# A gated cross-attention block on one core: a second buffer for the exponential, its clamp moved to VectorE, and a new written order

## The chip, the cores and the metric

The kernel runs on one core of one Trainium2 chip. The metric is the device time of one execution in microseconds. A core has five engines, each with its own in-order queue: PE (TensorE, matrix products into PSUM), VectorE (DVE in the rows), ScalarE (ACT), POOL (GpSimd) and SP (SyncE, which here only issues transfers). They meet through semaphores alone.

## What is computed

Two batches of 2048 rows of width 512 pass a cross-attention with additive scores over 77 text rows, and then a feed-forward block with fake-quantised activations and weights. What matters here is the first half:

```python
txt_proj = jnp.einsum('btd,de->bte', textual_features, Ws)
feat_proj = jnp.einsum('bfd,de->bfe', features, W)          # features: layer-normed x
h = jnp.tanh(txt_proj[:, None, :, :] + feat_proj[:, :, None, :] + b[None, None, :, :][..., 0, :])
rho = jnp.einsum('bftd,d->bft', h, w[:, 0])
rho = rho + (1.0 - qm)[:, None, :] * NEG
att = jax.nn.softmax(rho, axis=-1)
txt_h = jnp.einsum('bft,btd->bfd', att, textual_features)
...
x = x + jnp.tanh(g_ffn[0]) * _L0_ffn_ref(_layernorm(x, axis=-1), ...)
```

The tanh runs over 2 x 2048 x 77 x 512 elements; that is the bulk of the time.

## The kernel before

**Tiles.** The 512 features lie as four chunks of 128 partitions; a phase is one batch with one chunk, so there are eight phases (0 to 3 for the first batch, 4 to 7 for the second). In a phase `feat` holds the projected rows (128 x 2048 for the first batch; 128 x 1536 for the second, whose last 512 rows are handled by themselves afterwards), and each of the 77 text rows is one tanh with the text's value as a bias per partition (line 741). PE weighs each with the chunk of w and adds it into PSUM banks (line 1400, `score`).

**Groups.** Some of the text rows don't go through ScalarE. Four of them together are a group: with E = exp(2 feat) and constants exp(-2c), the weighted sum of the four tanh is a rational function of E. VectorE makes its denominator by three fused steps and an addition (lines 970, 973, 975, `x_poly`), its reciprocal (980, `x_recip`), and three products with E (992, `x_term`), and PE weighs the four results (terms 0 to 3, the reciprocal being term 0) like four tanh. `GROUPS` says how many groups each phase has. E is made by ScalarE in one exponential per phase (724, `exp_e`), clamped on POOL (625, `clamp_e`) and lies in one buffer; so the exponential of a phase waits for all products of the phase before (`term_ready`). POOL also makes each phase's constants (`tables`, some 52 small operations at line 588) and places the four weight columns of each group (633, `slide`).

**The written order.** `make_plan` sorts all 616 items of both batches (an item is one tanh or one term; items 0 to 307 belong to the first batch) into one list, `PLAN`, by a clock of assumed durations. PE walks it item by item, ScalarE does the tanh among the items in that order, three slots of the ring ahead at most, and VectorE does its side jobs and the operations of groups (`X_OPS`) at given item numbers. The side jobs are: maxima of rows of x (`MAX0_AT`, line 884), statistics and normalisation of the second batch's rows, copies of projected features out of PSUM (835), the quantisation of 15 blocks of weights (`JOB_AT`: 11 gate/up blocks and 4 down blocks, lines 1066 to 1087, each transposed by PE and copied back), mask additions (949) and the softmax pieces of the first batch. An engine doesn't wait at an item number as such; it only keeps the order, and waits at semaphores.

**After that.** The last 512 rows of the second batch are done with VectorE adding the text value (957, 308 times) and ScalarE taking tanh of twelve such pieces at once (747); pieces 0 to 23 may be written as soon as the last term is scored. Then come the softmax, the gates and the feed-forward block.

Of the kernel before, what the change touches and what calls it, by code (L numbers as in the profile page):

```python
# [7 lines left out]
def flamingo_gated_block(nc, x, ctx_in, q_mask, g_xattn, g_ffn, Ws, W, w, b, Wcw, bcw, Wcb, bcb,  # L8
# [12 lines left out]
    P = 128  # L21
# [25 lines left out]
    GROUPS = (3, 4, 4, 2, 4, 4, 4, 1)  # L47
# [5 lines left out]

    def make_plan():
        step, work = (1.91, 1.49), (28.0, 21.5)
        spread, lag, turn = (1.15, 1.08), 2.0, 6.0
        acts, terms, exps, ops = [], [], [], []
        clock, free = 0.0, 8.0
        ends = []
        for ph in range(PHASES):  # L60
            bt = ph // EC
            for t in range(4 * GROUPS[ph], T):
                if len(acts) >= EARLY:
                    clock += step[bt]
                acts.append((bt, clock, ("act", ph, t)))
            if ph % EC == EC - 1:
                ends.append(clock)
        for ph in range(PHASES):
            bt = ph // EC
            if ph == EC:  # L70
                free = max(free, ends[0] + 4.0 - turn)
            exps.append((free, ph))
            free += turn
            for j in range(GROUPS[ph]):
                one = work[bt] * spread[bt]
                ops.append((free, "poly", GROUP0[ph] + j))
                ops.append((free + 0.29 * one, "recip", GROUP0[ph] + j))
                for m in range(4):
                    done = free + (0.76 + 0.08 * m) * one
                    if m:  # L80
                        ops.append((done - 0.08 * one, m, GROUP0[ph] + j))
                    at = min(done + lag, ends[bt] - 0.01 * (4 * (GROUPS[ph] - j) - m))
                    if bt:
                        at = max(at, ends[0] + 0.01 * (4 * j + m + 1))
                    terms.append((bt, at, ("term", GROUP0[ph] + j, m)))
                free += one
        items = sorted(acts + terms, key=lambda a: a[:2])
        times = [at for _, at, _ in items]

        def key(at):  # L90
            return next((p for p, when in enumerate(times) if when >= at), len(times) - 1)

        return [what for _, _, what in items], {key(at): ph for at, ph in exps}, [(key(at), k, g) for at, k, g in ops]

    PLAN, EXP_E_AT, X_OPS = make_plan()
    assert len(PLAN) == LAST and all(k[0] == "act" for k in PLAN[:EARLY]) and len(EXP_E_AT) == PHASES
    ACT_NO, POS, FIRST_ACT, ACTS_TO = {}, {}, {}, [0] * (PHASES + 1)
    OPENS = {}
    for p, what in enumerate(PLAN):
        if what[0] == "act":  # L100
            _, ph, t = what
            FIRST_ACT.setdefault(ph, p)
            if p >= EARLY:
                ACT_NO[p] = len(ACT_NO)
            ACTS_TO[ph + 1] = len(ACT_NO)
            OPENS.setdefault((ph // EC, t // 32), p)
        else:
            _, g, m = what
            POS[g, m] = p
            OPENS.setdefault((next(ph for ph in range(PHASES) if GROUP0[ph + 1] > g) // EC, 0), p)  # L110
    ACT_AT = {a: p for p, a in ACT_NO.items()}
    NACT = len(ACT_NO)
    PHASE_OF = [ph for ph in range(PHASES) for _ in range(GROUPS[ph])]
    UNITS = []
# [4 lines left out]
    assert all(p < POS[g, 0 if k in ("poly", "recip") else k] for p, k, g in X_OPS)  # L119
# [11 lines left out]
    with stack:  # L131
# [13 lines left out]
        E = ring[:, 8 * S:9 * S]  # L145
# [41 lines left out]

        ident = sb("ident", [P, P])
# [7 lines left out]
        cpair = sb("cpair", [P, 2, GMAX, 2])  # L196
        coef = sb("coef", [P, 2, 4, GMAX])
        wterm = aux[:, 7040:7040 + 32 * GMAX].rearrange("p (s m g i) -> p s m g i", s=2, m=4, g=GMAX)
# [4 lines left out]
        wsum = sb("wsum", [P, EC])  # L203
        mask_last = sb("mask_last", [P, 1], i32)
# [99 lines left out]
        term_ready = sem("term_ready")  # L304
# [101 lines left out]
        FEAT_COPY_AT = {}  # L406
        for at, (f, k) in FEAT_AT.items():
            if k == EC - 1:
                ph = FEATS[f][0] * EC + FEATS[f][1] if f < len(FEATS) - 2 else PHASES
                FEAT_COPY_AT.setdefault(max(later(at), FIRST_ACT.get(ph - 1, 0) + 2), []).append((f, ph))  # L410

# [5 lines left out]
        JOB_AT = (59, 75, 91, 107, 123, 179, 204, 229, 262, 276, 290, 400, 430, 460, 490)  # L417
# [15 lines left out]
        MSTD_AT, SD_AT = 520, 530  # L433
# [8 lines left out]
        def _(sp):  # L442
# [45 lines left out]
            sp.wait_ge(xn_transposed, TILES)  # L488
            def transpose_in(n):
# [59 lines left out]
        def _(pool):  # L549
# [34 lines left out]
            def tables(ph):  # L584
                bt, e, s = ph // EC, ph % EC, ph % 2
# [6 lines left out]
                pool.wait_ge(ctab_ready, 1 if e == 0 else 2)  # L592
                if ph >= 2:
                    pool.wait_ge(term_ready, 3 * GROUP0[ph - 1])
                    pool.wait_ge(slide_ready, GROUP0[ph - 1])
                c = ctab[:, e, bt, :].rearrange("p (g q i) -> p g q i", q=2, i=2)
                w = wterm[:, s, :, :, :].rearrange("p m g (q i) -> p m g q i", q=2)
                sm, pr, co = cpair[:, 0, :, :], cpair[:, 1, :, :], coef[:, s, :, :]
                tt(sm, c[:, :, :, 0], c[:, :, :, 1], ALU.add)
                tt(pr, c[:, :, :, 0], c[:, :, :, 1], ALU.mult)  # L600
                tt(co[:, 3, :], sm[:, :, 0], sm[:, :, 1], ALU.add)
                tt(co[:, 0, :], pr[:, :, 0], pr[:, :, 1], ALU.mult)
                tt(co[:, 2, :], sm[:, :, 0], sm[:, :, 1], ALU.mult)
# [12 lines left out]
                for q in range(2):  # L616
                    for i in range(2):
                        tt(w[:, 0, :, q, i], co[:, 0, :], bcast[:, 0:GMAX], ALU.mult)
# [961 lines left out]
```

## Time and profile before

| | us |
|---|---|
| Median of 3 runs (1360.99 to 1362.38) | 1361.13 |
| The profiled execution, its own time | 1363.93 |
| Its span, first to last instruction | 1362.1 |
| Busy in the span: PE / VectorE / ScalarE / POOL | 1138.7 / 1173.4 / 1184.6 / 165.2 |
| Mean granted clock of TensorE | 0.97 |

The rows come from one profiled execution and its span; the time that counts is the median of runs. Busy shares are averages over stages that differ, so each stage is read by itself: the start to 49 us, the first batch to 568, the second to 972, its last quarter to 1100, and the feed-forward block.

### The profile page before, as it was taken

What the parts mean: (1) busy time and instruction counts of PE and PEld (TensorE: products, weight loads), DVE (VectorE), ACT (ScalarE), POOL (GpSimd) and SP (SyncE); (2) the same over time, 40 slices, a digit from 0 to 9 for tenths busy, and PEclk for the clock granted to TensorE, in tenths of its full rate; (3) what the DMA queues carried; (4) which work ended last, traced back from release to release, by engine and by line L of the source; (5) the groups of instructions that cost most, each with busy time, mean ns of one, the idle gap of its engine ahead of it and who ended that gap; (6) DMA issues with size and microseconds to landing.
All of it is one profiled execution on the core that took longest, in us unless ns stands there. A gap on an engine that the chain in (4) does not pass through costs nothing.

```text
span 1362.1 us, 17603 instructions
## 1 busy us (share of the span) xinstructions
PE 1138.7 (84%) x7053; PEld 341.5 (25%) x7053; DVE 1173.4 (86%) x1318; ACT 1184.6 (87%) x788; POOL 165.2 (12%) x353
## 2 busy tenths in 40 slices
PE   7898688687877787799898798897666689999998
PEld 5221111111211121122121121121111145444443
DVE  7999999997999799399999899862499958888777
ACT  5999999899999699999989889999999966555695
POOL 4402400302040320102103102010000000000000
PEclk9999999998999899899999999999898899999999
DMA  6000011100111001000000100000000005623196
GB/s 226 1 1 16 31 47 54 55 16 0 39 47 40 16 16 37 1 0 1 0 22 23 45 0 1 0 1 1 0 1 0 1 5 148 220 76 93 55 337 236
DMA packets 45110, 65.16 MB, mean 48 GB/s; under 512 B 19003, under 2 KB 21067, under 8 KB 45029
## 3 DMA queue, kind: packets, MB, share of 16 engines
q1 hardware_dynamic: 44128, 63.72, 14.5%
q8 instruction: 55, 0.90, 0.3%
q10 hardware_dynamic: 197, 0.32, 0.1%
q14 instruction: 26, 0.21, 0.0%
q0 software_dynamic: 704, 0.01, 0.0%
HBM read 46.20 MB, written 14.16 MB: 44 GB/s over the span
## 4 chain that ended last, share of the span: by engine, by line
ACT 32%; DVE 28%; PE 28%; issue 10%; POOL 1%; DMA 0%; ACTq 0%; DVEq 0%; POOLq 0%
ACT big L741 21%; PE ps L1532 11%; DVE big L980 9%; ACT big L747 9%; PE ps L1400 6%; PE ps L1549 6%; DVE big L992 5%; DVE big L973 4%; PE ps L1311 3%; DVE big L970 2%; DVE wsc L1066 1%; DVE bn L871 1%; DVE big L835 1%; PE ps L1372 1%; DVE big L975 1%
## 5 line engine op out<-in xcount | busy, mean ns | idle before, releaser
L741 ACT ACTIVATE big<-big,atxt 128x1536 f32<-128x1536 f32 (+1 forms) x503 | 849.8, 1772 | 41.9 <-PE ps L1400 40.9
L1400 PE MATMUL ps<-big,wslide 128*32 128x512 f32 x3584 | 536.8, 614 | 142.5 <-ACT big L741 139.4
L980 DVE RECIPROCAL big<-big 128x2048 f32<-128x2048 f32 (+1 forms) x26 | 295.0, 11345 | 0.2
L1400 PEld LDWEIGHTS ps<-big,wslide 128*32 128x32 f32 x3584 | 94.3, 110 | 528.6 <-ACT big L741 438.0
L957 DVE TENSOR_SCALAR big<-big,atxt 128x512 f32<-128x512 f32 x308 | 123.5, 479 | 53.4 <-PE ps L1400 51.1
L992 DVE TENSOR_TENSOR big<-big 128x2048 f32<-128x2048 f32 (+1 forms) x78 | 157.5, 2020 | 1.3
L1532 PE MATMUL ps<-aux,wgu 128*128 128x512 bf16 x680 | 146.9, 379 | 0.0
L1311 PE MATMUL ps<-big,aux 128*128 128x512 f32 x256 | 142.2, 645 | 1.5 <-ACT big L658 1.2
L1400 PE MATMUL ps<-big,xflat 128*32 128x512 f32 x728 | 115.4, 633 | 23.1 <-DVE big L992 13.0
L747 ACT ACTIVATE big<-big 128x6144 f32<-128x6144 f32 (+1 forms) x27 | 134.5, 5057 | 0.0
L1372 PE MATMUL ps<-big,wslide 128*32 128x512 f32 x616 | 91.1, 705 | 41.7 <-ACT big L747 41.7
L792 ACT ACTIVATE aux<-ps,xflat 128x512 f32<-128x512 f32 x88 | 60.4, 688 | 68.8 <-PE ps L1532 65.0
L973 DVE SCALAR_TENSOR_TENSOR big<-big,coef 128x2048 f32<-128x2048 f32 (+1 forms) x52 | 108.4, 2085 | 1.8
L1532 PEld LDWEIGHTS ps<-aux,wgu 128*128 128x128 bf16 x680 | 66.5, 98 | 80.0
L625 POOL TENSOR_SCALAR big<-big 128x2048 f32<-128x2048 f32 (+1 forms) x8 | 50.0, 6250 | 297.7 <-ACT big L724 297.7
L1255 DVE SCALAR_TENSOR_TENSOR big<-ps,xflat,aux 128x512 f32<-128x512 f32 x88 | 66.0, 750 | 17.7 <-PE ps L1532 13.4
L970 DVE SCALAR_TENSOR_TENSOR big<-big,coef 128x2048 f32<-128x2048 f32 (+1 forms) x26 | 54.2, 2085 | 31.1 <-POOL big L625 31.1
L1549 PE MATMUL ps<-wd,wgu 128*128 128x512 bf16 x352 | 76.1, 379 | 0.0
L1311 PEld LDWEIGHTS ps<-big,aux 128*128 128x128 f32 x256 | 39.5, 190 | 101.9 <-issue 99.2
L1258 DVE TENSOR_REDUCE xflat<-big 128x1 f32<-128x512 f32 x88 | 60.4, 687 | 3.0
L633 POOL COPY xflat<-aux 128x16 f32<-128x16 f32 x26 | 11.2, 447 | 348.4 <-PE ps L1400 348.4
L803 ACT ACTIVATE big<-big,gmax 128x1408 int16<-128x1408 f32 x32 | 46.2, 1454 | 3.5 <-DVE gmax L1218 3.5
(196 smaller groups left out, 774.3 us busy)
## 6 DMA issues: line engine op xcount, KB each, us to landing
aux<-in_x_dram SPq DMA_DIRECT2D x96, 256.0 KB, 2.8
out_dram<-aux SPq DMA_DIRECT2D x32, 256.0 KB, 3.6
hidden_spill<-big SPq DMA_DIRECT2D x6, 768.0 KB, 4.1
big<-hidden_spill SPq DMA_DIRECT2D x6, 768.0 KB, 8.2
wgu<-in_x_dram SPq DMA_DIRECT2D x11, 256.0 KB, 7.5
aux<-in_L_ffn_w_gate_dram SPq DMA_DIRECT2D x11, 256.0 KB, 2.6
aux<-in_L_ffn_w_up_dram SPq DMA_DIRECT2D x11, 256.0 KB, 2.9
aux<-in_L_ffn_w_down_dram SPq DMA_DIRECT2D x4, 704.0 KB, 4.0
```

The lines of the kernel that those rows point to most:

```text
L741: nc.scalar.activation(slot(a)[:, 0:WIDTH[bt]], feat[:, ph % 2, 0:WIDTH[bt]], ACT.Tanh, bias=atxt[:, e, bt * T + t:bt * T + t + 1]).then_i ...
L747: nc.scalar.activation(unit, unit, ACT.Tanh).then_inc(tanh_done, 1)
L957: v.tensor_scalar(ring[:, place(p)], feat[:, home, col:col + 512], atxt[:, e, T + t:T + t + 1], None, ALU.add).then_inc(sums_ready, 1)
L970: v.scalar_tensor_tensor(d, e, co[3], e, ALU.add, ALU.mult).then_inc(poly_step, 1)
L973: v.scalar_tensor_tensor(d, d, co[k], e, ALU.add, ALU.mult).then_inc(poly_step, 1)
L980: v.reciprocal(d, d).then_inc(recip_ready, 1)
L992: v.tensor_tensor(terms[m - 1][:, 0:width], src[:, 0:width], E[:, 0:width], ALU.mult).then_inc(term_ready, 1)
L1311: last = mm(bank(FB[n % 2]), w_sb[:, k, e * P:(e + 1) * P], xnT[:, k, part * 512:(part + 1) * 512], start=(k == 0), stop=(k == EC - 1), sk ...
L1372: last = mm(bank(LB)[32 * j:32 * j + 32, :], wslide[:, e, 31 - g:63 - g], ring[:, place(p)], start=(e == 0 and g == 0), stop=True, skip_gr ...
L1400: last = mm(bank(k)[32 * part:32 * part + 32, :], rows, piece[:, part * 512:(part + 1) * 512], start=opens, stop=True, skip_group_check=True)
L1532: last = mm(bank(3 * g + m % 3), wgu8[:, 2 * k + g, i * P:(i + 1) * P], xqT[:, rb % 2, k, :], start=(k == 0), stop=(k == EC - 1))
L1549: last = mm(bank(n % 6), hq[:, q % 2, i, j * P:(j + 1) * P], wd[:, i, :], start=(i == 0), stop=(i == IC - 1))
```

## The change

- **Groups:** 26 as before, but 12 instead of 13 in the first batch and 14 instead of 13 in the second.
- **E has two homes** in turn: the old place in the ring, and for phases 1 and 3 the tail of the buffer where rows of x were kept (`late`), for phases 5 and 7 the buffer of the second batch's rows. The exponential waits for the products of the phase before the last; that of phase 1 waits for the maxima of the rows that lay there (`first_done`), that of phase 5 for the end of the normalisation.
- **The clamp** of E moves from POOL to VectorE, ahead of each phase's first polynomial.
- **The tables** of constants are made in three goes on POOL (phase 0; phases 1 to 3; phases 4 to 7) and kept for all phases; the first go can start earlier, as its exponential stands earlier on ScalarE.
- **The order:** a new `make_plan` counts the side jobs; the exponentials get fixed item numbers (worked through: 13, 57, 134, 197, 300, 375, 432, 509). The last terms of groups 2, 11 and 25 become items 80, 280 and 606. `MAX0_AT` moves from items 9 to 12 to items 30 to 60, five weight jobs move behind item 308.
- **Other moves:** the spread of the gate columns goes from VectorE to POOL at the start; the mask additions are fewer; the copy of the down scales moves behind item 616; SP waits for the last product before it loads the rows for the feed-forward block.
- `POOLED` is false for every group, so all products stay on VectorE, and the code for products on POOL (`pooled_terms`) issues nothing.

```diff
-    GROUPS = (3, 4, 4, 2, 4, 4, 4, 1)
+    GROUPS = (3, 3, 3, 3, 4, 3, 4, 3)
...
+    POOLED = [False] * NG
+    POOLED_TO = [sum(POOLED[:g]) for g in range(NG + 1)]
+    TAILS_TO = [g - POOLED_TO[g] for g in range(NG + 1)]
...
-        E = ring[:, 8 * S:9 * S]
...
+        E_HOME = [ring[:, 8 * S:9 * S], late[:, 0:S]] * 2 + [ring[:, 8 * S:9 * S], aux[:, 2048:4096]] * 2
+        coef = aux[:, 7040:7040 + PHASES * 4 * GMAX].rearrange("p (s m g) -> p s m g", s=PHASES, m=4)
+        wterm = aux[:, 7168:7168 + PHASES * 16 * GMAX].rearrange("p (s m g i) -> p s m g i", s=PHASES, m=4, g=GMAX)
...
-        MAX0_AT = {EARLY + i // 4: [j for j in range(BT) if j // 4 == i // 4] for i in range(BT)}
-        TEXT_AT = {10 + 14 * (e - 1): e for e in range(1, EC)}
+        MAX0_AT = {30 + 2 * i: i for i in range(BT)}
+        TEXT_AT = {10 + 6 * (e - 1): e for e in range(1, EC)}
...
-        CTAB_AT = 55
-        SPREAD_AT, CROW_AT, MASK_AT = 13, 27, 10
+        CTAB_AT = 34
+        CROW_AT, MASK_AT = 27, 10
...
-        JOB_AT = (59, 75, 91, 107, 123, 179, 204, 229, 262, 276, 290, 400, 430, 460, 490)
+        JOB_AT = (50, 66, 100, 125, 268, 286, 396, 412, 428, 444, 460, 474, 488, 502, 516)
...
-        MSTD_AT, SD_AT = 520, 530
+        MSTD_AT, SD_AT, SCOL_AT = 520, 536, LAST + 4
+
+        EXP_E_AT = {13: 0}
+        for ph in range(1, PHASES):
+            fed = max(at for at, (n, k) in FEAT_AT.items() if n == feats_for(ph) - 1)
+            EXP_E_AT[later(fed) + 8] = ph
+        EXP_P = {ph: p for p, ph in EXP_E_AT.items()}
+
+        def make_plan():
+            step, exp_e, clamp = (1.91, 1.49), (1.9, 1.5), (1.25, 1.0)
+            poly, recip, prod, pooled = (8.4, 6.5), (12.9, 9.75), (2.25, 1.75), (5.7, 4.4)
+            lag, clock, free, pool_free = 2.5, 0.0, 8.0, 0.0
...
+            tables = ((MAX0_AT, 0.62), (BIAS_AT, 0.35), (STATS_AT, 0.62), (NORM_AT, 0.48), (MAX1_AT, 0.62), (COPY_AT, 0.63),
+                      ({later(at): n for at, (n, k) in FEAT_AT.items() if k == EC - 1}, 0.63), (CHAIN_AT, 1.6),
+                      (QUANT_AT, 0.95), (WCOPY_AT, 0.7), (RHO_AT, 0.7), (SHIFT_AT, 1.1), (SUMS_AT, 3.4))
+            chores = sorted((when(p), cost) for table, cost in tables for p in table if EARLY <= p < LAST)
...
+                ops.append((run(poly[bt] + (clamp[bt] if first else 0.0)), "poly", g))
+                if bt and ends[0] - recip[bt] - 1.0 < free < ends[0] + 3.5:
...
+                    free = max(free, ends[0] + 3.5)
+                ops.append((run(recip[bt]), "recip", g))
...
+            sp.wait_ge(tail_ready, 2 * TAILS_TO[NG])
...
+            nc.gpsimd.tensor_copy(wcb_bc, cwcol.unsqueeze(3).to_broadcast([P, 2, EC, P])).then_inc(wc_spread, 1)
...
-            def clamp_e(ph):
-                cols = E[:, 0:WIDTH[ph // EC]]
-                pool.wait_ge(e_raw, ph + 1)
-                nc.gpsimd.tensor_scalar(cols, cols, math.exp(-2 * LIMIT), math.exp(2 * LIMIT), ALU.max, ALU.min)\
-                  .then_inc(e_ready, 1)
...
-            for ph in range(PHASES):
-                tables(ph)
-                clamp_e(ph)
-                for g in range(GROUP0[ph], GROUP0[ph + 1]):
-                    slide(g)
-                if ph == 0:
-                    for e in range(1, EC):
-                        clamp_text(e)
+            tables(0, 0, 1)
+            slide(0)
+            slide(1)
+            for e in range(1, EC):
+                clamp_text(e)
+            for g in range(NG):
...
+                if g == 0:
+                    tables(0, 1, EC)
+                if g == 1:
+                    tables(1, 0, EC)
+                if g + 2 < NG:
+                    slide(g + 2)
...
             early_tanh(0, 0, FIRST)
+            c_table(0, 1)
             copy_feat_first(1)
...
             def exp_e(ph):
                 width = WIDTH[ph // EC]
                 act.wait_ge(feat_ready, feats_for(ph))
-                if ph:
-                    act.wait_ge(term_ready, 3 * GROUP0[ph])
-                else:
+                if ph == 0:
                     act.wait_ge(scored, EARLY)
-                nc.scalar.activation(E[:, 0:width], feat[:, ph % 2, 0:width], ACT.Exp, scale=2.0).then_inc(e_raw, 1)
...
+                if ph == 1:
+                    act.wait_ge(first_done, 1)
+                if ph == 5:
+                    act.wait_ge(max_ready, BT)
+                    act.wait_ge(xn_transposed, TILES)
+                if ph >= 2:
+                    tails_done(act, GROUP0[ph - 1] - 1)
+                nc.scalar.activation(E_HOME[ph][:, 0:width], feat[:, ph % 2, 0:width], ACT.Exp, scale=2.0)\
+                  .then_inc(e_raw, 1)
...
+                e, d = E_HOME[ph][:, 0:width], poly[g % 2][:, 0:width]
+                if g == GROUP0[ph]:
+                    dve.wait_ge(e_raw, ph + 1)
+                    v.tensor_scalar(e, e, math.exp(-2 * LIMIT), math.exp(2 * LIMIT), ALU.max, ALU.min).then_inc(e_ready, 1)
...
                 if p in MAX0_AT:
-                    for i in MAX0_AT[p]:
-                        row_max(x_first(i), i)
+                    i = MAX0_AT[p]
+                    last = row_max(x_first(i), i)
+                    if i == BT - 1:
+                        last.then_inc(first_done, 1)
...
-                if p == later(SD_AT + BEHIND):
+                if p == SCOL_AT:
                     dve.wait_ge(sd_transposed, 1)
+                    dve.wait_ge(slide_ready, NG)
                     v.tensor_copy(scol, bank(TB[0])).then_inc(scol_ready, 1)
```

## Rows read from the trace of the kernel before

**Rows 1.** Windows of the stages: stretch, length, busy us (instructions) of each engine
```profile
49.00:568.00 519.00, 404.95 (x2742) 94.46 (x2737) 475.84 (x335) 483.29 (x256) 103.69 (x198) 0.96 0.09 27
568.00:972.00 404.00, 354.18 (x1995) 76.62 (x1989) 331.37 (x208) 379.48 (x261) 46.76 (x119) 0.99 0.02 8
972.00:1100.00 128.00, 85.91 (x581) 20.03 (x582) 123.98 (x307) 128.00 (x30) 0.00 (x0) 0.88 0.00 1
```

**Rows 2.** Groups by form, ScalarE's tanh: xcount | busy, mean ns | idle before
```profile
L741 ACT ACTIVATE big<-big,atxt 128x2048 f32<-128x2048 f32 x247 | 470.8, 1989 | 23.7 <-PE ps L1400 23.6
L741 ACT ACTIVATE big<-big,atxt 128x1536 f32<-128x1536 f32 x256 | 379.1, 1563 | 18.2 <-PE ps L1400 17.4
```

**Rows 3.** Timeline of ScalarE: start, us, line, operation, xcount [idle before]
```profile
462.37 1.91 ACT L724 ACTIVATE big<-big 128x2048 f32<-128x2048 f32 x1 [9.82 <-DVE big L992]
472.94 60.78 ACT L741 ACTIVATE big<-big,atxt 128x2048 f32<-128x2048 f32 x32 [1.09 <-PE ps L1400]
777.78 1.48 ACT L724 ACTIVATE big<-big 128x1536 f32<-128x1536 f32 x1 [6.30 <-DVE big L992]
893.27 79.26 ACT L741 ACTIVATE big<-big,atxt 128x1536 f32<-128x1536 f32 x54 [1.33 <-PE ps L1400]
```

**Rows 4.** Waits: who waited for whom: us in total, times, longest
```profile
DVE big L970 <- POOL big L625: 31.1, 4, 9.2
ACT big L724 <- DVE big L992: 18.3, 3, 9.8
```

**Rows 5.** Timelines of POOL and VectorE around 163 us
```profile
162.64 7.27 POOL L625 TENSOR_SCALAR big<-big 128x2048 f32<-128x2048 f32 x1 [17.91 <-ACT big L724]
162.89 7.04 DVE L835 TENSOR_SCALAR sgu<-wsc 128x2 f32<-128x2 f32 x1
```

**Rows 6.** Groups by form, VectorE, first then second batch: a group's operations
```profile
L980 DVE RECIPROCAL big<-big 128x2048 f32<-128x2048 f32 x13 | 168.3, 12943 | 0.0
L992 DVE TENSOR_TENSOR big<-big 128x2048 f32<-128x2048 f32 x39 | 89.1, 2285 | 0.4
L973 DVE SCALAR_TENSOR_TENSOR big<-big,coef 128x2048 f32<-128x2048 f32 x26 | 61.2, 2352 | 0.9
L975 DVE TENSOR_SCALAR big<-big,coef 128x2048 f32<-128x2048 f32 x13 | 16.7, 1287 | 0.5
L980 DVE RECIPROCAL big<-big 128x1536 f32<-128x1536 f32 x13 | 126.7, 9746 | 0.2
L992 DVE TENSOR_TENSOR big<-big 128x1536 f32<-128x1536 f32 x39 | 68.4, 1755 | 0.9
L973 DVE SCALAR_TENSOR_TENSOR big<-big,coef 128x1536 f32<-128x1536 f32 x26 | 47.3, 1819 | 0.9
```

**Rows 7.** Timeline of VectorE: first and last of one weight job's six rows
```profile
134.91 1.21 DVE L1066 TENSOR_REDUCE wsc<-aux 128x2 f32<-128x1024 f32 x1
138.09 0.17 DVE L835 TENSOR_SCALAR sgu<-wsc 128x2 f32<-128x2 f32 x1
```

**Rows 8.** Timelines of VectorE and ScalarE where the written order begins
```profile
44.14 2.46 DVE L884 TENSOR_REDUCE mxn<-wgu 128x1 f32<-128x512 f32 x4
47.93 7.17 DVE L949 TENSOR_SCALAR negm<-negm,wsum 12x1 f32<-12x1 f32 x32
55.13 4.24 DVE L884 TENSOR_REDUCE mxn<-wgu 128x1 f32<-128x512 f32 x7
62.26 4.54 DVE L1103 COPY aux<-cols 128x1024 f32<-128x1024 f32 x1
48.88 7.67 ACT L741 ACTIVATE big<-big,atxt 128x2048 f32<-128x2048 f32 x4
56.45 1.90 ACT L724 ACTIVATE big<-big 128x2048 f32<-128x2048 f32 x1
```

**Rows 9.** Timeline of VectorE at the end of the second batch
```profile
919.44 9.60 DVE L957 TENSOR_SCALAR big<-big,atxt 128x512 f32<-128x512 f32 x24 [6.41 <-PE ps L1400]
973.70 2.47 DVE L957 TENSOR_SCALAR big<-big,atxt 128x512 f32<-128x512 f32 x6 [44.66 <-PE ps L1400]
```

More of the change, by code:

```diff
@@ L52, in flamingo_gated_block @@
     T0 = 4 * GROUPS[0]
[L54 to L59, printed above, removed]
-        for ph in range(PHASES):
[L61 to L106, printed above, removed]
-        else:
-            _, g, m = what
-            POS[g, m] = p
-            OPENS.setdefault((next(ph for ph in range(PHASES) if GROUP0[ph + 1] > g) // EC, 0), p)
@@ new lines, in flamingo_gated_block @@
+        PLAN, X_OPS = make_plan()
+        assert len(PLAN) == LAST and all(k[0] == "act" for k in PLAN[:EARLY])
+        ACT_NO, POS, FIRST_ACT, ACTS_TO = {}, {}, {}, [0] * (PHASES + 1)
+        OPENS = {}
+        for p, what in enumerate(PLAN):
+            if what[0] == "act":
+                _, ph, t = what
+                FIRST_ACT.setdefault(ph, p)
+                if p >= EARLY:
+                    ACT_NO[p] = len(ACT_NO)
+                ACTS_TO[ph + 1] = len(ACT_NO)
+                OPENS.setdefault((ph // EC, t // 32), p)
+            else:
+                _, g, m = what
+                POS[g, m] = p
+                OPENS.setdefault((PHASE_OF[g] // EC, 0), p)
@@ new lines, in flamingo_gated_block, with tails_done @@
+        ACT_AT = {a: p for p, a in ACT_NO.items()}
+        NACT = len(ACT_NO)
+        assert all(p < POS[g, 0 if k in ("poly", "recip") else k] for p, k, g in X_OPS)
+        FEAT_COPY_AT = {}
+        for at, (f, k) in FEAT_AT.items():
+            if k == EC - 1:
+                ph = FEATS[f][0] * EC + FEATS[f][1] if f < len(FEATS) - 2 else PHASES
+                FEAT_COPY_AT.setdefault(max(later(at), FIRST_ACT.get(ph - 1, 0) + 2), []).append((f, ph))
+        def tails_done(eng, g):
+            if POOLED[g]:
+                eng.wait_ge(pooled_ready, 2 * POOLED_TO[g + 1])
+            else:
+                eng.wait_ge(tail_ready, 2 * TAILS_TO[g + 1])
@@ new lines, in tables @@
+                for q in range(2):
+                    tt(sm[:, :, :, q], c[:, :, :, q, 0], c[:, :, :, q, 1], ALU.add)
+                    tt(pr[:, :, :, q], c[:, :, :, q, 0], c[:, :, :, q, 1], ALU.mult)
+                tt(co[:, :, 3, :], sm[:, :, :, 0], sm[:, :, :, 1], ALU.add)
+                tt(co[:, :, 0, :], pr[:, :, :, 0], pr[:, :, :, 1], ALU.mult)
+                tt(co[:, :, 2, :], sm[:, :, :, 0], sm[:, :, :, 1], ALU.mult)
+                tt(co[:, :, 2, :], co[:, :, 2, :], pr[:, :, :, 0], ALU.add)
@@ L943, in masks @@
                 last.then_inc(masks_step, 1)
-                for ph in range(PHASES):
-                    dve.wait_ge(masks_step, ph + 1)
+                n = 1
+                for ph, size in enumerate(GROUPS):
+                    same = [other for other in range(ph - ph % EC, ph) if GROUPS[other] == size]
+                    col = wsum[:, ph % EC:ph % EC + 1]
+                    if same:
+                        ins = v.tensor_tensor(wsum_to[:, ph:ph + 1], wsum_to[:, same[-1]:same[-1] + 1], col, ALU.add)
+                    else:
+                        ins = v.tensor_scalar(wsum_to[:, ph:ph + 1], col, 1.0, None, ALU.mult)
+                    ins.then_inc(masks_step, 1)
+                    n += 1
+                    dve.wait_ge(masks_step, n)
+                    if size in GROUPS[ph + 1:ph - ph % EC + EC]:
+                        continue
                     for part in range(Q4):
-                        rows = slice(32 * part, 32 * part + 4 * GROUPS[ph])
+                        rows = slice(32 * part, 32 * part + 4 * size)
                         shifted_mask = negm[rows, 0, ph // EC:ph // EC + 1]
-                        last = v.tensor_scalar(shifted_mask, shifted_mask, wsum[rows, ph % EC:ph % EC + 1], None, ALU.add)
+                        last = v.tensor_scalar(shifted_mask, shifted_mask, wsum_to[rows, ph:ph + 1], None, ALU.add)
                     last.then_inc(masks_step, 1)
+                    n += 1
+                    dve.wait_ge(masks_step, n)
             dve.wait_ge(consts_ready, 2)
```

187 lines of the change are left out of this document (123 added, 64 removed).

## The prediction

> **What bounds the kernel now.** I read the stages first, as windows over the span [rows 1]: columns are the stretch, its length, and the busy time of PE, PE's weight loads, VectorE, ScalarE and POOL. The work is in three of them: the first batch (49 to 568), the second batch (568 to 972) and the last quarter of it in its other layout (972 to 1100). What stands before 49 and after 1100 is not edited, save for some small work put into the start. In the first batch ScalarE is busy 483.3 of 519 us and VectorE 475.8, in the second 379.5 and 331.4 of 404.
>
> Busy shares don't say which of the two is the bound; ScalarE's rows do. It has 247 wide and 256 narrow tanh, and the idle time before them is 23.7 and 18.2 us, released by PE's scoring [rows 2]. When nothing holds it, a tanh comes every 60.78/32 = 1.899 us (wide) and 79.26/54 = 1.468 us (narrow) [rows 3]. So the first batch needs 247 x 1.899 + 4 exponentials of 1.9 + one of 1.5 = 478 us of its 519: 41 us are lost. The second needs 256 x 1.468 + 3 x 1.48 = 380 of 404: 24 us are lost. ScalarE would be the bound, and something holds it up for 65 us.
>
> What holds it up is VectorE. In three of eight phases the exponential waited on ScalarE until the last product of the phase before had left the only E buffer, 18.3 us together [rows 4], 9.82 and 6.30 of it in two places [rows 3]. After that VectorE in its turn waited 31.1 us for POOL's clamp of E [rows 4]. The clamp does more harm: a scale move of two columns that began 0.25 us after a clamp took 7.04 us and ended with it [rows 5]. VectorE so falls behind the written order, PE stands at a product that is not there, and ScalarE, three slots later, stands too.
>
> **The change, part by part.** *Groups.* A group replaces four tanh by 3 fused steps, an addition, a reciprocal and 3 products: 3 x 2.35 + 1.29 + 12.94 + 3 x 2.29 = 28.1 us wide, 3 x 1.82 + 1.0 + 9.75 + 3 x 1.76 = 21.5 us narrow [rows 6] (1.0 is 1.29 x 3/4, an estimate). The number stays 26, but the first batch has 12 instead of 13, the second 14. ScalarE: +4 x 1.899 = +7.6 us and -4 x 1.468 = -5.9 us, +1.7 in sum. VectorE: -28.1 and +21.5.
>
> *Weight jobs.* Of eleven gate/up jobs five move to the second batch. One lasts from 134.91 to 138.26, 3.3 us [rows 7], and its copy from PSUM some 0.6 (an estimate, half of the job's 1.21 us reduction): 3.9, so -19.5 and +19.5 us on VectorE. Their loads move along on SP's queue, each behind the quantisation of the job before; that is 14 items or more, over 14 x 1.468 = 20 us ahead, so I cost them at nothing. PE's transposes move too, into its idle time: PE is busy 354 of 404 us there [rows 1].
>
> *Clamp.* Eight clamps of 128x2048 or 128x1536 go to VectorE, at the price of the one-input addition of the same shape: 4 x 1.29 + 4 x 1.0 = 9.2 us [rows 6]. POOL's price was 31.1 us of waits and 7 of the stretched move. The Trainium skill speaks against this step: Perfetto Trace Analysis, section Optimizing Scalar/DVE Operations, says that work may be offloaded from a saturated VectorE, even to GPSIMD, though the shared read port may spoil it. By the rule's first half the step would cost those 9.2 us; here the row bears out its second half.
>
> *Spread and masks.* The spread of the gate columns on VectorE stood for 4.54 us under a clamp [rows 8]; it goes to POOL's start, where I cost it between 0 and 4 us and take 1, since VectorE's short one-input operations of the start can be held by it as the move of [rows 5] was. The mask additions fall from 32 to 20.
>
> *Second E buffer.* The exponential of phase 2 and later waits for the phase before the last, whose products are 43 items old or more: 18.3 us of waits go. With E early and clamped on VectorE's own queue, the 31.1 go too.
>
> *VectorE's balance.* First batch: 475.8 - 28.1 - 19.5 - 4.5 - 7 + 5.2 = 422 us, against 486 for ScalarE (251 x 1.899 + 9.1). It is no longer near the bound. Second batch: 331.4 + 21.5 + 19.5 + 3 = 375, against 252 x 1.468 + 4.4 = 374. There they are level; that is the weak point.
>
> *A new wait.* The second buffer of phase 1 lies where rows of x were kept, so its exponential waits until VectorE has taken their 16 row maxima. The exponential stands at item 57 of ScalarE's queue (last feature step of phase 1 at 46, + 3, + 8); the last maximum stands at item 60 of VectorE's, behind group 2's polynomial at item 59. I add both queues up. VectorE enters its loop at 44.1, with the maxima gone from there [rows 8]; nine small mask operations (1.4 between two rows) and 20 of 7.17/32 = 0.22 take it to 50.0. ScalarE starts its loop at 48.9, does four tanh and the exponential and ends it at 58.4 [rows 8]. From 58.4 VectorE has, in order: a clamp 1.3, three polynomials 25.1, two reciprocals 25.9, six products 13.7, 16 maxima at 4.24/7 = 0.6, one weight job's 3.3, four feature copies (0.6, an estimate like the maxima) and some 1.5 of short ones: 82.8, to 141. ScalarE reaches item 57 after 42 tanh, 48.9 + 79.8 + 2 = 131. So it stands 10 us, and behind it all tanh of its queue; PE and then nobody else waits. Back-to-back starts lie some 0.05 to 0.1 us closer than durations sum, so I take 9.5.
>
> *What is late next.* First batch: 486 + 9.5 + 4 for short waits (after the stop VectorE is ahead by what ScalarE lost) = 499, against 519: -20. Second batch: the 6.30 goes, and 24 - 6.3 = 17.5 of PE-released idle I leave, since VectorE is as loaded as before: 374 + 17.5 = 392, against 404: -12. The last stage: VectorE has 24 additions (9.6 us) laid out before it, and then stood 44.7 us [rows 9]. By the new order the last product is item 606 of 616, nine or so tanh before the end, 13 us, so the 9.6 still fit; if not, ScalarE waits at most half of them, 5. The tables made once on POOL are used from group 3, over 60 us after they start. I cost them at nothing; their cover is phase 0's reciprocals, and if it fails PE waits at group 3.
>
> **Sum.** -20 - 12 + 1 = -31 us: span 1362.1 to 1331, the profiled execution's own 1363.93 to 1333. The median of the runs shown, 1361.13, lies 2.8 under that execution: 1330.
>
> **Rivals.** (a) No wait at the exponential of phase 1, if VectorE is 10 us quicker in phase 0 than added up: 1320.5. Against it: all its terms but the copies are rows. (b) VectorE sets the end of the second batch. For: 375 against 374. Then that batch keeps its 404: 1342. It decides once VectorE idles over 404 - 375 = 29 us there. Against: before, of 72.6 idle, 51 were the tail [rows 9] and most of the rest POOL's clamps. (c) The short waits of the second batch vanish, as the order now counts side jobs: -17.5, 1312.5. (d) Slower: the nine weight jobs of the second batch, four before, hold VectorE at PE's transposes, whose places in PE's order follow tanh; each stop puts off products, for which PE then stands. To lose 31 and 3 more, the batch must last 426, VectorE idle 51 us, over 5 for each job. Nothing of that size stands in the idle time before. (e) The change gives nothing: ScalarE's floor goes up by 1.7 us and waits take other names: 1361 to 1363. For it speaks that ScalarE was at 93% already.
>
> **How the numbers follow.** Forecast (1324 to 1338) 0.61; (a) 0.08; (b) 0.17, 1338 to 1346; (c) 0.07; (d) 0.04; (e) 0.03. The range leaves out the outer part of (b) and (c), and (d), (e): 1317 to 1343. About 0.2% (2.7 us) is what a measurement of this kernel can tell from no change: faster 0.94, same 0.02, slower 0.04.
>
> **What would show it.** In the profile after: ScalarE's exponentials without idle before them, save that of phase 1 with 8 to 11 us released by a row maximum; no POOL instruction over 128x1536; VectorE busy about 420 us in the first batch and idle before its end; wide tanh x251 with under 6 us of idle; the second batch some 392 us long with 12 to 20 us of idle before narrow tanh; the last stage 128 us. Wrong, if VectorE is idle before products in the first batch, if the polynomial waits for POOL's tables, or if the additions of the last stage begin after the last tanh of the second batch.

## The result and the profile after

| | before | after |
|---|---|---|
| Median, 4 runs each | 1361.06 (1359.68 to 1362.38) | 1331.34 (1329.76 to 1332.13) |
| The profiled execution, its own time | 1363.93 | 1332.13 |
| Its span | 1362.1 | 1330.1 |
| Busy in the span: PE / VectorE / ScalarE / POOL | 1138.7 / 1173.4 / 1184.6 / 165.2 | 1124.9 / 1157.8 / 1183.2 / 72.4 |

The ratio is 0.978 (95% interval 0.9763 to 0.9797): 30 us less. 1330 was forecast, with 1317 to 1343 as the range.

The windows of the changed kernel's two batches first, cut where they begin and end; columns are the stretch, its length, and the busy time with the count of instructions of PE, its weight loads, VectorE, ScalarE and POOL, then the granted clock.

```profile
49.70:546.40 496.70, 393.00 (x2688) 89.59 (x2688) 427.82 (x273) 484.84 (x260) 40.74 (x94) 0.97 0.08 23
546.40:940.10 393.70, 356.53 (x2046) 81.14 (x2046) 364.47 (x257) 377.54 (x261) 5.26 (x12) 0.99 0.05 15
```

The stage after them is ScalarE's long tanh; its first and last rows, before and then after:

```profile
972.43 10.52 ACT L747 ACTIVATE big<-big 128x6144 f32<-128x6144 f32 x2
1067.66 40.20 ACT L747 ACTIVATE big<-big 128x6144 f32<-128x6144 f32 x9
```

```profile
940.08 10.53 ACT L820 ACTIVATE big<-big 128x6144 f32<-128x6144 f32 x2
1051.24 24.57 ACT L820 ACTIVATE big<-big 128x6144 f32<-128x6144 f32 x6 [0.20 <-DVE big L1043]
```

Beside [rows 1], cut at the same places of the program (48.9, 568.5, 972.4 before): the first batch is 496.7 instead of 519.6 us, the second 393.7 instead of 403.9. That is -22.9 and -10.2. The stage of long tanh takes 135.7 us (940.08 to 1075.81) instead of 135.4 (972.43 to 1107.86). The 128 us of [rows 1] are the length of a cut inside it and say nothing of its end. The start is 0.8 longer, and the span 32.0 shorter. VectorE has 428 us of work in the first batch instead of 476.

Groups by form, ScalarE's tanh (count | busy, mean ns | idle before them, who ended it), which answer [rows 2]:

```profile
L814 ACT ACTIVATE big<-big,atxt 128x2048 f32<-128x2048 f32 x251 | 476.5, 1988 | 2.9 <-PE ps L1501 2.7
L814 ACT ACTIVATE big<-big,atxt 128x1536 f32<-128x1536 f32 x252 | 372.6, 1563 | 16.2 <-PE ps L1501 15.7
```

The idle time before wide tanh has gone from 23.7 to 2.9 us; that before narrow tanh has hardly moved, 18.2 to 16.2. The waits (who for whom: us, times, longest) and ScalarE's timeline, beside [rows 3, 4]:

```profile
ACT wd L797 <- DVE mxn L957: 9.0, 1, 9.0
ACT big L814 <- PE ps L1501: 18.4, 20, 1.4
DVE big L1053 <- ACT big L797: 23.4, 2, 19.2
```

```profile
142.24 1.91 ACT L797 ACTIVATE wd<-big 128x2048 f32<-128x2048 f32 x1 [9.01 <-DVE mxn L957]
144.05 119.35 ACT L814 ACTIVATE big<-big,atxt 128x2048 f32<-128x2048 f32 x63
```

The 18.3 us of exponentials that waited for products, and VectorE's 31.1 us for POOL, are in no row any more. One stop is new: the exponential of phase 1 stood 9.01 us for the last maximum of the rows that lie in its buffer. VectorE's timeline shows that maximum, and the clamp in its new place:

```profile
59.22 1.23 DVE L1053 TENSOR_SCALAR big<-big 128x2048 f32<-128x2048 f32 x1 [4.16 <-ACT big L797]
141.47 0.68 DVE L957 TENSOR_REDUCE mxn<-wd 128x1 f32<-128x512 f32 x1
```

The clamp takes 1.23 us, where POOL needed 7.27 [rows 5].

### The profile page after: what moved, and what is told of

The parts are those of the page before. It is cut to its first block and busy times, and to the rows that moved or that the text cites. A ratio compares the mean times of both kernels' runs of the same rounds, so it can differ in the third digit from the quotient of the medians.

```text
span 1330.1 us, 17407 instructions
## 1 busy us (share of the span) xinstructions
PE 1124.9 (85%) x7031; PEld 339.9 (26%) x7053; DVE 1157.8 (87%) x1313; ACT 1183.2 (89%) x788; POOL 72.4 (5%) x182
## 5 line engine op out<-in xcount | busy, mean ns | idle before, releaser
L814 ACT ACTIVATE big<-big,atxt 128x2048 f32<-128x2048 f32 (+1 forms) x503 | 849.0, 1775 | 19.0 <-PE ps L1501 18.4
L1069 DVE RECIPROCAL big<-big 128x1536 f32<-128x1536 f32 (+1 forms) x26 | 291.7, 11220 | 0.2
L1501 PEld LDWEIGHTS ps<-big,wslide 128*32 128x32 f32 x3592 | 94.7, 109 | 524.9 <-ACT big L814 437.2
L1501 PE MATMUL ps<-big,xflat 128*32 128x512 f32 x720 | 109.8, 602 | 1.3 <-DVE big L1069 1.3
L1062 DVE SCALAR_TENSOR_TENSOR big<-big,aux 128x1536 f32<-128x1536 f32 (+1 forms) x40 | 79.2, 1979 | 1.4
L1087 DVE TENSOR_TENSOR big<-big 128x1536 f32<-128x1536 f32 (+1 forms) x28 | 55.5, 1983 | 1.7
L1469 PEld LDWEIGHTS ps<-big,wslide 128*32 128x32 f32 x616 | 20.4, 121 | 106.7 <-ACT big L820 60.1
L1651 PEld LDWEIGHTS ps<-wd,wgu 128*128 128x128 bf16 x352 | 34.4, 98 | 41.3
```

Of the source, the lines that this page charges most:

```text
L814: nc.scalar.activation(slot(a)[:, 0:WIDTH[bt]], feat[:, ph % 2, 0:WIDTH[bt]], ACT.Tanh, bias=atxt[:, e, bt * T + t:bt * T + t + 1]).then_i ...
L1062: v.scalar_tensor_tensor(d, d, co[k], e, ALU.add, ALU.mult).then_inc(poly_step, 1)
L1069: v.reciprocal(d, d).then_inc(recip_ready, 1)
L1469: last = mm(bank(LB)[32 * j:32 * j + 32, :], wslide[:, e, 31 - g:63 - g], ring[:, place(p)], start=(e == 0 and g == 0), stop=True, skip_gr ...
L1501: last = mm(bank(k)[32 * part:32 * part + 32, :], rows, piece[:, part * 512:(part + 1) * 512], start=opens, stop=True, skip_group_check=True)
L1651: last = mm(bank(n % 6), hq[:, q % 2, i, j * P:(j + 1) * P], wd[:, i, :], start=(i == 0), stop=(i == IC - 1))
```

## The experiments

Each is a version of the kernel before or after with the change that its heading names; "..." marks what a cut leaves out, and all compute the whole output. Ratios, and gains on the kernel before, are against runs of that kernel beside each experiment (medians 1361.4 to 1362.3 us).

**1. The stop at phase 1 taken away.** The exponential goes from item 57 to item 70, past the maxima.

```diff
-            EXP_E_AT[later(fed) + 8] = ph
+            EXP_E_AT[later(fed) + 8 if ph > 1 else 70] = ph
```

> The changed kernel, with the exponential of phase 1 at item 70 in place of 57, so that it comes behind the last row maximum (item 60). If ScalarE is the bound and its 9.0 us stop at item 57 is lost for good, the time falls by 9, from 1331 to 1322. If VectorE sets the pace (rival), the stop only gave VectorE time that it then needs: the 9 us come back as waits before tanh and the time stays at 1328 to 1332.

1322.07 us (1321.42 to 1322.70), ratio 0.9712 (0.9698 to 0.9727). No exponential waits, and the idle time of tanh is as it was:

```profile
L814 ACT ACTIVATE big<-big,atxt 128x2048 f32<-128x2048 f32 x251 | 476.5, 1989 | 2.9 <-PE ps L1501 2.7
L814 ACT ACTIVATE big<-big,atxt 128x1536 f32<-128x1536 f32 x252 | 372.5, 1564 | 16.1 <-PE ps L1501 15.7
```

The stop cost its full 9 us: nothing behind it made good what ScalarE lost.

**2. One more group in the first batch**, on top of 1: 27 groups.

```diff
-    GROUPS = (3, 3, 3, 3, 4, 3, 4, 3)
+    GROUPS = (3, 4, 3, 3, 4, 3, 4, 3)
```

> As the one before, and with 4 groups in place of 3 in phase 1: 13 groups in the first batch, 27 in all. VectorE was busy 430 of 500 us of the first batch after the change; a group costs it 28.1 us and takes 4 x 1.90 = 7.6 us from ScalarE. ScalarE the bound: 1331 - 9 - 7.6 = 1314.5. VectorE the bound (458 of some 483 us): waits before tanh as in the kernel before, 1320 or more.

1314.07 us (1313.15 to 1314.57), ratio 0.9653 (0.9639 to 0.9667): 8.0 us less than experiment 1, for four tanh of 1.9 us. In the first batch VectorE has room for 28 us more: the idle time before wide tanh is 2.7 us.

**3. One buffer again**, in the new order. Each exponential waits for all products of the phase before and stands at a later item.

```diff
-        E_HOME = [ring[:, 8 * S:9 * S], late[:, 0:S]] * 2 + [ring[:, 8 * S:9 * S], aux[:, 2048:4096]] * 2
+        E_HOME = [ring[:, 8 * S:9 * S]] * 8
...
-        for ph in range(1, PHASES):
-            fed = max(at for at, (n, k) in FEAT_AT.items() if n == feats_for(ph) - 1)
-            EXP_E_AT[later(fed) + 8] = ph
+        EXP_E_AT.update({at: ph for ph, at in enumerate((79, 151, 217, 300, 393, 465, 550), 1)})
...
-                if ph >= 2:
-                    tails_done(act, GROUP0[ph - 1] - 1)
+                if ph:
+                    tails_done(act, GROUP0[ph] - 1)
```

> The changed kernel with one buffer for E: every exponential waits for the last product of the phase before, and stands behind it in the order (items 79, 151, 217, 300, 393, 465, 550); the clamp stays on VectorE. The wait for the row maxima goes too, as the second home isn't used: -9. If the second buffer is worth what the exponentials waited before (18.3 us), the time is 1331 - 9 + 18 = 1340. If those waits came from VectorE's lateness and not from the one buffer (the two edits remove the same wait), only VectorE's own stop at each phase is left, some 3 us each beside its slack: 1324 to 1327.

1332.93 us (1331.78 to 1333.23), ratio 0.9789 (0.9773 to 0.9806), between the two. It has no stop at phase 1, so it is to be compared with experiment 1: the second buffer is worth 1332.9 - 1322.1 = 10.9 us in the new order, not 18.3. Waits of exponentials and of VectorE, and the group of the last stage's long tanh:

```profile
ACT big L790 <- DVE big L1080: 5.7, 2, 5.4
DVE big L1046 <- ACT big L790: 34.5, 8, 16.9
L813 ACT ACTIVATE big<-big 128x6144 f32<-128x6144 f32 x25 | 131.4, 5316 | 2.4 <-DVE big L1036 2.3
```

Only 5.7 us are exponentials that stood, nearly all of it at phase 7. VectorE stands 34.5 us for the exponentials, and at the end of the second batch it is late: the long tanh after it, which has 0.2 us of idle time after the change, waits 2.3 for its additions. With the idle time before narrow tanh (17.7 us instead of 16.1) these make 5.7 + 2.1 + 1.6 = 9.4 of the 10.9. In the first batch, one buffer costs nothing that a row shows (2.7 us of idle before wide tanh); in the second VectorE has no such room.

**4. The clamp alone**, on VectorE in the kernel before; one buffer, the old order.

```diff
-                clamp_e(ph)
...
+                if g == GROUP0[ph]:
+                    dve.wait_ge(e_raw, ph + 1)
+                    v.tensor_scalar(e, e, math.exp(-2 * LIMIT), math.exp(2 * LIMIT), ALU.max, ALU.min).then_inc(e_ready, 1)
```

> The kernel before with one part alone: the clamp of E on VectorE, one buffer and the old order kept. VectorE wins 31.1 us of waits for POOL and some 15 us of stretched one-input operations, and pays 9.2. If the two edits remove the same wait, adding up the queues gives 1361 - 17 = 1344. If the buffer is what counts, the exponentials still wait their 18.3 and the gain is under 8: 1353 or more.

1347.90 us (1346.66 to 1350.44), ratio 0.9905 (0.989 to 0.9919): 13.5 us less, between the two numbers expected. The exponentials still wait 16.9 us; the idle time before wide tanh falls from 23.7 to 12.8.

```profile
ACT big L717 <- DVE big L988: 16.9, 3, 9.8
L734 ACT ACTIVATE big<-big,atxt 128x2048 f32<-128x2048 f32 x247 | 470.4, 1989 | 12.8 <-PE ps L1396 12.6
```

**5. The second buffer alone**, clamp on POOL, old order with the exponentials 14 us earlier in the planner. The lines that give E its two homes, and the waits that guard what lies there, are left out of this cut and the next.

```diff
-            exps.append((free, ph))
+            exps.append((free - 14.0 if ph else free, ph))
...
-                if ph:
-                    act.wait_ge(term_ready, 3 * GROUP0[ph])
+                if ph >= 2:
+                    act.wait_ge(term_ready, 3 * GROUP0[ph - 1])
```

> The kernel before with the other part alone: two homes for E, each exponential some 14 us earlier in the old order, the clamp still on POOL. If the two edits remove the same wait (VectorE without a clamped E between two phases), this one alone must give at least what the clamp alone gave (13.5 us): adding up the queues gives 1361 - 25, and VectorE's one-input operations that a clamp still stretches take some 7 to 10 of it back: 1340 to 1346. If the clamp on POOL is the real loss, it stays, and the gain is under 8: 1353 or more.

1338.57 us (1337.78 to 1339.50), ratio 0.9827 (0.9812 to 0.9841): 23.2 us less, a little more than expected. No exponential waits for a product. POOL still clamps 128x2048 in 7.08 us, but the polynomial no longer stands for it: E is ready before VectorE comes to it. The idle time before wide tanh stays higher than in experiment 4:

```profile
L748 ACT ACTIVATE big<-big,atxt 128x2048 f32<-128x2048 f32 x247 | 470.9, 1989 | 17.9 <-PE ps L1410 17.6
```

**6. Both, in the old order.**

```diff
-            exps.append((free, ph))
+            exps.append((free - 14.0 if ph else free, ph))
...
-                clamp_e(ph)
...
-                if ph:
-                    act.wait_ge(term_ready, 3 * GROUP0[ph])
+                if ph >= 2:
+                    act.wait_ge(term_ready, 3 * GROUP0[ph - 1])
...
+                    v.tensor_scalar(e, e, math.exp(-2 * LIMIT), math.exp(2 * LIMIT), ALU.max, ALU.min).then_inc(e_ready, 1)
```

> The kernel before with both parts, two homes for E and the clamp on VectorE, and the old order, groups and weight jobs kept. The buffer alone gave 23.2 us, the clamp alone 13.5. If they add up, 1361.5 - 37 = 1325. If they are substitutes, the pair gives what the better one gives, and adding up the queues has it at 22 us: 1337 to 1341; what the changed kernel has beyond that is then the order's.

1341.08 us (1339.95 to 1341.65), ratio 0.9843 (0.9827 to 0.9859): 21.0 us less. So 13.5 and 23.2 do not add up; the pair gives no more than the buffer alone. Once E has two homes, the clamp's move to VectorE gains nothing in the old order. The groups by form:

```profile
L741 ACT ACTIVATE big<-big,atxt 128x2048 f32<-128x2048 f32 x247 | 471.0, 1991 | 18.2 <-PE ps L1406 18.1
L741 ACT ACTIVATE big<-big,atxt 128x1536 f32<-128x1536 f32 x256 | 379.3, 1564 | 17.6 <-PE ps L1406 16.9
```

The rest, 1341.1 to 1331.3 with the new stop and to 1322.1 without it, comes with the rest of the edit: the order, the groups, the jobs and the smaller moves (tables, spread, masks). Most of it lies before wide tanh, 18.2 us here and 2.9 after. PE's own waits in the first batch say how: first the longest of this kernel's (49 to 545), then of the change (49 to 540).

```profile
PE ps L1406 <- ACT big L741: 84.6, 109, 2.6
PE ps L1406 <- DVE big L995: 9.7, 8, 2.5
PE ps L1406 <- DVE big L983: 4.3, 2, 2.5
```

```profile
PE ps L1501 <- ACT big L814: 100.1, 118, 11.8
```

In the old order PE stands 14.0 us for products and reciprocals that are not there at their item (in the kernel before 10.2 + 9.6 = 19.8 us). In the new order it never does in the first batch. What does this, the order or the relief of VectorE, is the question of the next three, and of experiment 2 once more.

**7. The jobs back** (five weight jobs more in the first batch), **8. the groups back** (13 and 13), and **9. the jobs back without the stop** of phase 1.

```diff
-        JOB_AT = (50, 66, 100, 125, 268, 286, 396, 412, 428, 444, 460, 474, 488, 502, 516)
+        JOB_AT = (59, 75, 91, 107, 123, 179, 204, 229, 262, 276, 290, 400, 430, 460, 490)
```

```diff
-    GROUPS = (3, 3, 3, 3, 4, 3, 4, 3)
+    GROUPS = (3, 4, 4, 2, 4, 4, 4, 1)
```

> The changed kernel with the old places of the weight jobs: five of them are again in the first batch. VectorE there 428 + 19.5 = 447 of 497 us, still with room: 1330 to 1333, no change. If relieving VectorE in the first batch is what brought the gain (rival), 10 us or more of it go: 1341 or more.

> The changed kernel with the old counts of groups (3, 4, 4, 2, 4, 4, 4, 1), 13 in each batch. ScalarE loses 7.6 us of tanh in the first batch and gets 5.9 in the second: 1331.3 - 1.7 = 1329.6. VectorE in the first batch 428 + 28 = 456 of 489, with room. If the shift of a group to the second batch brought part of the gain (rival), waits before tanh return in the first batch: 1335 or more.

> The change with its exponential of phase 1 at item 70 (the 9.0 us stop gone) and the old places of the weight jobs, so five more of them, 19.5 us on VectorE, in the first batch. With the stop gone VectorE has 9 us less time to get ahead in the first batch, so this is the harder test of whether moving the jobs away was needed. If ScalarE alone is the bound: first batch as without the jobs, 487.3 us long with 428 + 19.5 = 448 us of VectorE in it, and the time stays at that of the change without its stop, 1320 to 1324. If the relief of VectorE carried part of the gain: idle time before wide tanh rises from 2.9 us to above 8, and the time is 1328 or more.

Jobs back: 1330.65 us (1330.32 to 1331.72), ratio 0.977 (0.9755 to 0.9784). Groups back: 1329.92 (1329.55 to 1330.64), ratio 0.9763 (0.9747 to 0.978). Jobs back without the stop: 1323.21 (1321.50 to 1323.77), ratio 0.9707 (0.9691 to 0.9722), against 0.9712 for experiment 1. None of them differs from its neighbour by more than the runs scatter (the old groups were to bring 1.7 us by ScalarE's rows, and brought 1.4); the idle time before wide tanh is 2.5, 2.7 and 3.3 us. In the last of them VectorE has 445 us of work in 487 of the first batch, and it is still no bound:

```profile
49.70:537.00 487.30, 393.69 (x2728) 91.86 (x2725) 444.95 (x312) 483.98 (x258) 53.03 (x94) 0.98 0.09 29
```

So neither relief carries the gain by itself; the order does, or either relief in place of the other. There is no run with both taken back: the new planner then places some operations behind the items that need them. The trace of experiment 2 speaks for the order. First batch of experiment 6, then of experiment 2 with the longest of PE's waits in it:

```profile
49.00:545.00 496.00, 396.57 (x2724) 93.31 (x2728) 467.83 (x336) 477.84 (x256) 72.88 (x193) 0.98 0.09 29
```

```profile
49.70:529.40 479.70, 390.77 (x2692) 89.41 (x2688) 455.90 (x284) 477.02 (x254) 45.77 (x95) 0.98 0.08 24
PE ps L1501 <- ACT big L814: 88.7, 117, 2.6
```

VectorE is busy for 94.3% of the stretch in experiment 6 and for 95.0% in experiment 2. In the first PE stands 14.0 us for its products and reciprocals, in the second never. So a lighter VectorE is not what removes these waits. That leaves where its work stands in the order; of the smaller moves no row shows a price, and in experiment 6 no other engine waits for POOL. Which of the order's edits counts (side jobs in its clock, the exponentials at fixed items, the maxima later) stays open.

**10. The clamp back on POOL**, all else as after.

> The changed kernel with the clamp of E back on POOL, two homes and the new order kept. If the edits are substitutes, E is clamped long before VectorE wants it: only phase 0 waits (7.1 in place of 1.3, which makes the wait at the exponential of phase 1 some 5 us longer), and in the second batch, where VectorE has no room, one-input operations stretched by a clamp cost up to 5 us each: 1336 to 1345. If clamp and buffer add up as the prediction wrote them (31 and 7 us for the clamp), 1360.

1339.38 us (1338.70 to 1339.54), ratio 0.9832 (0.9817 to 0.9846): 8.0 us more. The waits and the narrow tanh:

```profile
ACT wd L807 <- DVE mxn L967: 13.5, 1, 13.5
DVE big L1066 <- POOL big L687: 36.0, 2, 24.7
L824 ACT ACTIVATE big<-big,atxt 128x1536 f32<-128x1536 f32 x252 | 372.8, 1563 | 19.6 <-PE ps L1508 19.1
```

The stop of phase 1 is 13.5 us instead of 9.0, as the first clamp holds VectorE up ahead of the maxima, and the idle time before narrow tanh is 3.4 us longer: 4.5 + 3.4 of the 8.0. Most of the 36 us for which VectorE waited for POOL is idle time that VectorE has anyway here: after, it stands 23.4 us at the same place for the exponential itself.

**11. One group less in the second batch**, and **12. the feature steps moved**, both on top of experiment 2. They ask what the 16 us before narrow tanh are. PE's timeline of the changed kernel shows the place: line 1501 scores (six matmuls are one item; `wslide` is a tanh, `xflat` a product or a reciprocal), line 1408 is a feature step, a quarter of the projection of 512 rows, which PE takes in at every second item.

```profile
591.47 1.06 PE L1501 MATMUL ps<-big,xflat 128*32 128x512 f32 x6
592.36 1.03 PE L1501 MATMUL ps<-big,wslide 128*32 128x512 f32 x6
593.32 1.12 PE L1408 MATMUL ps<-big,aux 128*128 128x512 f32 x2
594.38 1.06 PE L1501 MATMUL ps<-big,xflat 128*32 128x512 f32 x6
```

```profile
593.45 1.57 ACT L814 ACTIVATE big<-big,atxt 128x1536 f32<-128x1536 f32 x1 [1.16 <-PE ps L1501]
596.35 4.51 ACT L814 ACTIVATE big<-big,atxt 128x1536 f32<-128x1536 f32 x3 [1.33 <-PE ps L1501]
```

From product to product PE takes 594.38 - 591.47 = 2.91 us, and one tanh is scored in it; ScalarE's starts lie 2.90 us apart, where alone they would lie 1.468 apart. PE stands for nobody here: it is the bound for a few items.

```diff
-    GROUPS = (3, 4, 3, 3, 4, 3, 4, 3)
+    GROUPS = (3, 4, 3, 3, 4, 3, 3, 3)
```

```diff
+        STEPS_2 = (314, 316, 327, 330, 333, 337, 341, 343, 349, 350, 353, 354, 356, 359, 362, 364,
+                   387, 391, 394, 397, 399, 401, 403, 405, 413, 416, 419, 421,
+                   464, 467, 469, 472, 474, 477, 486, 488, 492, 495, 496, 498, 536, 539, 541, 555, 557, 558, 559, 567)
+        second = sorted(at for at in FEAT_AT if at >= PER_B)
+        FEAT_AT.update(dict(zip(STEPS_2, [FEAT_AT.pop(at) for at in second])))
```

> 27 groups become 26: the kernel with the exponential of phase 1 at item 70 and thirteen groups in the first batch, which gave 1314.1 us, loses one of its fourteen groups of the second batch. That takes 21.5 us off VectorE there (363 busy of 393 before) and gives ScalarE four narrow tanh, 4 x 1.468 = 5.9 us. If the 16.1 us of idle time before narrow tanh come from VectorE's load (so the prediction put it, and its rival b): that idle time falls by 5 us or more, and the time is 1315 or less. If they come from PE's pace (a feature step, a product and a tanh's scoring in a row take 2.9 us of PE for one tanh of 1.468): the idle time stays within 15 to 17.5, and the time is 1319 to 1321.

> The same kernel (1314.1 us) with its 48 feature steps of the second batch laid out by hand at other items of PE's order, away from the runs of products; nothing is added or left out, and VectorE's work is the same. If PE's pace beside products makes the 16.1 us of idle time before narrow tanh, most of the stops of 1.0 to 1.4 us go: idle 6 to 9 us, time 1304 to 1308. If VectorE's load or order makes them: idle 15 us or more, time 1313 to 1315.

One group less: 1321.18 us (1320.85 to 1321.81), ratio 0.9694 (0.9677 to 0.9711), 7.1 us more than experiment 2, where four tanh more cost 5.9. VectorE was relieved of 21.5 us, and the idle time did not fall:

```profile
L814 ACT ACTIVATE big<-big,atxt 128x1536 f32<-128x1536 f32 x256 | 378.4, 1562 | 16.7 <-PE ps L1501 16.4
```

Steps moved: 1303.94 us (1303.68 to 1304.20), ratio 0.9568 (0.9553 to 0.9582), 10.1 us less than experiment 2, with 48 steps of PE at other items. What hangs on their places moved along: six of VectorE's twelve copies of the features stand one to six items earlier, and the planner moved two terms and two products of one group by a few items. No work was added or taken away:

```profile
L819 ACT ACTIVATE big<-big,atxt 128x1536 f32<-128x1536 f32 x252 | 372.7, 1563 | 5.5 <-PE ps L1506 4.7
```

The idle time falls from 16.1 to 5.5 us. Two thirds of it were PE's pace where feature steps lie among products. This version takes 58 us less than the kernel before and 27 less than the change.

## Why the prediction was right

The time and the stages came out as worked out: first batch -22.9 us against -20, second -10.2 against -12, start +0.8 against +1, the last stage 0.3 us longer where no change was forecast. In some of these terms the size held without its reason, as shown below. Step by step:

- **What bounds the kernel:** right for the first batch, where ScalarE set the time in experiments 1 and 2. In the second it is PE for a few items at a time (experiment 12). Four wide tanh more or less are worth 7.6 us by their rows and 8.0 by experiment 2.
- **The new wait:** right, and almost to size: 9.01 us against 9.5 by adding up both queues. The last maximum ended at 142.15 (forecast: 141), and ScalarE reached its exponential at 133.2 (forecast: 131). Experiment 1 shows that all of it is lost time: without the stop the kernel takes what rival (a) put without a wait, 1322.1 us against 1320.5.
- **Prices:** the clamp 1.23 us against 1.29; VectorE's first batch 427.8 us against 422, its second 364.5 against 375. The first difference and half of the second are phase 4's clamp and first polynomial: 7.4 us of them now fall into the first batch, 1.8 before. No row has VectorE or PE waiting for POOL's tables.
- **The start:** the size was right and the reason wrong. POOL's spread cost nothing that a row shows; PE's wait for the transfer of the gate columns was 5.5 us instead of 4.4, and it is anything from 4.7 to 6.2 in the twelve experiments. So the size came out by luck.
- **The clamp and the skill's rule:** the Trainium skill (Perfetto Trace Analysis, Optimizing Scalar/DVE Operations) lets work be offloaded from a saturated VectorE, even to GPSIMD, and warns of the shared port. Experiments 4 and 10 bear out the warning: with the clamp on VectorE the kernel is 13.5 us shorter in the old order with one buffer, and 8.0 in the new one with two. Experiments 5 and 6 don't: in the old order with two buffers the move gained nothing (23.2 us with the clamp on POOL, 21.0 on VectorE). There no row waits for the clamp. How much of its price is the port, and how much POOL's 7.1 us for it, isn't shown.
- **Where the stalls go: wrong as a sum.** The prediction set 18.3 us to the second buffer and, beside it, 31.1 us of waits and a stretched move to the clamp, as if each were a cost of its own. They are one chain (exponential, clamp, polynomial, product, next exponential), and the two cuts stand in for each other: 13.5 us for the clamp alone, 23.2 for the buffer alone, 21.0 for both. What the two don't give, 10 us with the new stop and 19 without it, came with the rest of the edit, by experiments 2 and 7 to 9 from the written order. The total held because the stage's sum was made against ScalarE's floor and not from the waits.
- **Short waits of the first batch: right in size, wrong in reason.** The prediction left 4 us for them, since fewer groups and jobs put VectorE far from its bound; 2.9 were there. But each relief taken back alone changes nothing (experiments 7 to 9), and with VectorE 95% busy the idle time is 2.7 us (experiment 2). The order, which the prediction gave no price in this batch, removed them.
- **The second batch:** 17.5 us of idle time were left standing and 16.2 are there, but the reason given, VectorE as loaded as before, is false. Rival (b), VectorE as the bound, is false in the changed kernel for the same reason (experiment 11), though in experiment 3 VectorE is late there. That 17.5 came so near was luck. Rival (c), the end of the short waits, did not come from an order that counts VectorE's side jobs: two thirds of the waits belong to PE's feature steps and went when these were moved.

## What to carry to other kernels

Make the sum of a change against the floor of the engine that bounds each stage, and don't add up the waits that it removes: waits on one chain stand in for each other. Where a written order puts a step of one engine by its item number, add up both queues to that item: the stop here cost its full 9 us. And where the bound engine still idles for a moment at a time, lay the feeder's rows over that moment before the cause is named: here PE's 2.91 us for one tanh stood in plain rows.

## What had not been expected of the hardware

In one place of experiment 5, POOL's instructions and VectorE's held each other up in both directions, and a product with two inputs was held too. There (timelines of VectorE, then POOL) a product, 2.29 us elsewhere, took 4.97 while POOL's clamp ran. POOL's copy of 16 columns, 0.20 us elsewhere, then took 1.99 and ended with the next product.

```profile
151.63 4.97 DVE L999 TENSOR_TENSOR big<-big 128x2048 f32<-128x2048 f32 x1
156.63 2.29 DVE L999 TENSOR_TENSOR big<-big 128x2048 f32<-128x2048 f32 x1
```

```profile
149.96 7.08 POOL L627 TENSOR_SCALAR wd<-wd 128x2048 f32<-128x2048 f32 x1 [4.76 <-ACT wd L731]
157.00 1.99 POOL L635 COPY xflat<-aux 128x16 f32<-128x16 f32 x1
167.75 0.20 POOL L635 COPY xflat<-aux 128x16 f32<-128x16 f32 x1 [8.77 <-PE ps L1410]
```

The Trainium skill (SBUF — State Buffer, section SBUF: two separate sides) says that the port pair of the two is held for a whole instruction and the other fully blocks. The copy agrees, and so does the move of [rows 5]. The product agrees only in part: it ended at 156.60, before the clamp's end at 157.04, so it was held for 2.7 of the 5.4 us that the clamp still ran by its row. Spans on POOL are rough in these profiles, so whether the product went on before the clamp was done stays open.
